# Packed weight loads and another order of the products ahead of the attention loop, in a two-layer Perceiver kernel on eight cores

### What does this kernel compute?

```python
def _L0_xattn_ref(hidden_q, kv_c, Wq, w_kc_q, w_kc_kv, W_qr, W_kr, Wo):
    q_hk = (hidden_q @ Wq.T).reshape(b, s, H, K)             # H=16, K=128
    q_big = jnp.einsum('bshk,hkq->bshq', q_hk, w_kc_q)       # q=192
    kv_rope = kv_c * cos[None] + _rotate_half(kv_c) * sin[None]
    q_r = jnp.einsum('bshq,hqr->bhsr', q_big, W_qr)          # r=64
    k_r = jnp.einsum('bld,hdr->bhlr', kv_rope, W_kr)         # l=1601, d=64
    scores = jnp.einsum('bhsr,bhlr->bhsl', q_r, k_r)
    attn = jax.nn.softmax(scores, axis=-1)
    ctx_c = jnp.einsum('bhsl,bld->bhsd', attn, kv_rope)
    ctx_lat = jnp.einsum('bhsd,hkd->bshk', ctx_c, w_kc_kv)
    return ctx_lat.reshape(b, s, H * K) @ Wo.T

x = x + _L0_xattn_ref(_layernorm(x), ctx_512, ...)           # the change is here
x = x + _L0_attn_ref(_layernorm(x), ...)
x = x + _L0_ffn_ref(_layernorm(x), ...)                      # 16 experts
x = x + _L1_xattn_ref(_layernorm(x), ctx_512, ...)
x = x + _L1_attn_ref(_layernorm(x), ...)                     # a WKV scan
x = x + _L1_ffn_ref(_layernorm(x), ...)                      # 64 experts
```

### Which lines change?

- The host packs the folding, query and key weights into four loads of four heads each (1216 KB), on all 128 partitions. The 192 rows of w_kc_q and W_qr are cut into 128 and 64 in place of 96 and 96.
- The rope table and the first latents, padded with zeros by the host, come in one load of 832 KB, right after x. The second latents come between the third and the fourth pack.
- TensorE takes the first latents' transposes as soon as the norm is out, with the first quarter's (four heads') products between them. The scores start when that quarter's queries are there; the products of the other three quarters stand between the scores. More dummy matmuls stand ahead (14 and 18 in place of 10, then 3 and 2).
- VectorE makes the low part of the first keys out of PSUM, where ScalarE copied them and GpSimd subtracted.
- The second batch's transposes move from key tiles 0, 3, 6, 9 to 3, 5, 8, 10 of unit 0.

```diff
--- before.py
+++ after.py
@@ -30,7 +30,13 @@
...
+PACK = [0]
+for width in (4 * DK, 2 * DK, 4 * RR, 2 * RR, 2 * P, HC * 4 * DK):
+    PACK.append(PACK[-1] + width)
@@ -250,25 +256,20 @@
...
         self.wkckv = sb(first, "wkckv", [DK, HEADS, DC])
         self.wo = sb(first, "wo", [DK, HEADS, HID])
-        self.raw = [sb(first, f"raw{b}", [P, KT, DC]) for b in range(BATCH)]
-        self.table = sb(first, "table", [P, KT, 2, DC // 2])
+        self.front = sb(first, "front", [P, 2, KT * DC])
+        self.raw1 = sb(first, "raw1", [P, KT * DC])
+        self.table = self.front[:, 0, :].rearrange("p (t i f) -> p t i f", t=KT, i=2)
+        self.raw = [t.rearrange("p (t d) -> p t d", t=KT) for t in (self.front[:, 1, :], self.raw1[:, :])]
         self.prod = [sb(first, f"prod{b}", [P, 2, KT, DC]) for b in range(BATCH)]
-        self.kraw = sb(first, "kraw", [DC, KPAD])
-        self.wkr = sb(first, "wkr", [P, PAIRS, P])
         self.AT = sb(first, "AT", [P, PAIRS, DK])
         self.t2 = sb(first, "t2", [DK, HEADS, 2, DC])
         self.qT = sb(first, "qT", [DK, HEADS, TOK])
...
-        self.wqr = sb(first, "wqr", [CC, 2, 2, PAIRS, RR])
...
@@ -278,9 +279,9 @@
...
-        self.bank_at, self.bank_t2 = (bank[0], bank[4]), (bank[1], bank[7])
-        self.bank_q, self.bank_Q = (bank[2], bank[3], bank[5], bank[6]), (bank[4], bank[5], bank[4], bank[5])
-        self.bank_kt = [(bank[6], bank[7], bank[2], bank[3]), (bank[6],) * 4]
+        self.bank_at, self.bank_t2 = ([bank[i][:, cols] for i in (0, 2, 3, 2)] for cols in (slice(0, 2 * P), slice(2 * P, 4 * P)))
+        self.bank_q, self.bank_Q = (bank[2], bank[6], bank[5], bank[6]), (bank[4], bank[7], bank[4], bank[5])
+        self.bank_kt = [(bank[6], bank[7], bank[3], bank[5]), (bank[6],) * 4]
@@ -294,26 +295,11 @@
     def loads(self, sp):
         src = self.core.src
-        sp.wait_ge(self.s_raw0, 1)
-        def latents(b):
-            sp.dma_start(self.raw[b][:, 0:KT - 1, :],
-                         src["ctx"][b, 0:(KT - 1) * P, :].rearrange("(p t) d -> p t d", t=KT - 1)).then_inc(self.s_ctx_in[b], 16)
-            sp.dma_start(self.raw[b][0:KLAST, KT - 1, :], src["ctx"][b, (KT - 1) * P:KEYS, :]).then_inc(self.s_ctx_in[b], 16)
-        sp.dma_start(self.wkcq[:, 0], src["wkcq"][0]).then_inc(self.s_aw[0], 16)
-        sp.dma_start(self.wqr[:, 0], src["wqr"][0]).then_inc(self.s_aw[0], 16)
-        for n in range(2):
-            cols = slice(4 * n * DK, (4 * n + 4) * DK)
-            sp.dma_start(self.wq[:, 0, :, cols], src["wq"][0][:, :, cols]).then_inc(self.s_wq[n], 16)
-        sp.dma_start(self.wkr[:, 0:4], src["wkr"][0]).then_inc(self.s_wkr[0], 16)
-        sp.dma_start(self.table[:], src["rope_table"]).then_inc(self.s_tab, 16)
-        latents(0)
-        sp.dma_start(self.wkcq[:, 1], src["wkcq"][1]).then_inc(self.s_aw[1], 16)
-        sp.dma_start(self.wqr[:, 1], src["wqr"][1]).then_inc(self.s_aw[1], 16)
-        sp.dma_start(self.wkr[:, 4:8], src["wkr"][1]).then_inc(self.s_wkr[1], 16)
-        sp.dma_start(self.wq[:, 1], src["wq"][1]).then_inc(self.s_wq[2], 16)
-        latents(1)
+        sp.dma_start(self.front[:, :, :].rearrange("p i d -> p (i d)"), src["front"]).then_inc(self.s_ctx_in[0], 16)
+        for n in range(3):
+            sp.dma_start(self.pack[n][:, :], src["pack"][n]).then_inc(self.s_pack[n], 16)
+        sp.dma_start(self.raw1[:, :], src["latents1"]).then_inc(self.s_ctx_in[1], 16)
+        sp.dma_start(self.pack[3][:, :], src["pack"][3]).then_inc(self.s_pack[3], 16)
         sp.dma_start(self.wkckv[:], src["wkckv"]).then_inc(self.s_fold, 16)
         sp.dma_start(self.wo[:], src["woT"]).then_inc(self.s_fold, 16)
@@ -332,8 +318,7 @@
...
-        eng.wait_ge(self.s_tab, 16)
+        eng.wait_ge(self.s_ctx_in[b], 16)
         done = self.s_prod[min(part, 1)]
         eng.tensor_tensor(pairs(prod[:, :, 0, :]), pairs(raw[:, :, :]), freq(0, 0, half), ALU.mult).then_inc(done, 1)
         for to, at, i0 in ((0, half, 0), (half, 0, half // 2)):
@@ -360,50 +345,51 @@
...
-    def project_weights(self, pe, hg, j):
+    def project_weights(self, pe, n, j):
         if j == 0:
-            pe.wait_ge(self.s_aw[hg], 32)
-        for cc in range(2):
+            pe.wait_ge(self.s_pack[n], 16)
+            if n == 2:
+                pe.wait_ge(self.s_klo, 3)
+        for part in range(2):
             for k in range(2):
-                last = pe.matmul(self.bank_at[hg][64 * k:64 * k + 64, j * P:(j + 1) * P],
-                                 self.wqr[:, hg, cc, 2 * j + k, :], self.wkcq[:, hg, cc, 2 * j + k, :],
-                                 start=(cc == 0), stop=(cc == 1))
-        if j == 3:
+                rows, at = (slice(64 * k, 64 * k + CB), j) if part else (slice(0, P), 2 * j + k)
+                wkcq = self.pack[n][rows, PACK[part] + at * DK:PACK[part] + (at + 1) * DK]
+                wqr = self.pack[n][rows, PACK[2 + part] + at * RR:PACK[2 + part] + (at + 1) * RR]
+                last = pe.matmul(self.bank_at[n][64 * k:64 * k + 64, j * P:(j + 1) * P], wqr, wkcq,
+                                 start=(part == 0), stop=(part == 1))
+        if j == 1:
             last.then_inc(self.s_at, 1)
-    def key_weights(self, pe, hg, part):
-        if part == 0:
-            pe.wait_ge(self.s_wkr[hg], 16)
-            pe.wait_ge(self.s_ats, hg + 1)
-            if hg:
-                pe.wait_ge(self.s_kraw, 4)
-        for j in (2 * part, 2 * part + 1):
-            last = pe.matmul(self.bank_t2[hg][:, j * P:(j + 1) * P], self.AT[:, 4 * hg + j, :], self.wkr[:, 4 * hg + j, :],
-                             start=True, stop=True)
+    def key_weights(self, pe, n):
+        pe.wait_ge(self.s_ats, n + 1)
+        for j in range(2):
+            last = pe.matmul(self.bank_t2[n][:, j * P:(j + 1) * P], self.AT[:, 2 * n + j, :],
+                             self.pack[n][:, PACK[4] + j * P:PACK[4] + (j + 1) * P], start=True, stop=True)
+        last.then_inc(self.s_t2, 1)
+    def heads_queries(self, pe, n, part, xT):
+        if part == 0 and n in (1, 2):
+            pe.wait_ge(self.s_klo, 1 if n == 1 else 4)
+        for i in (2 * part, 2 * part + 1):
+            for c in range(HC):
+                at = PACK[5] + (4 * c + i) * DK
+                last = pe.matmul(self.bank_q[n][:, i * P:(i + 1) * P], self.pack[n][:, at:at + DK],
+                                 xT[:, c, :], start=(c == 0), stop=(c == HC - 1))
         if part:
-            last.then_inc(self.s_t2, 1)
-    def heads_queries(self, pe, n, i, xT):
-        h = 4 * n + i
-        if i == 0:
-            pe.wait_ge(self.s_wq[min(n, 2)], 16)
-            if n == 3:
-                pe.wait_ge(self.s_kraw, 4)
-        for c in range(HC):
-            last = pe.matmul(self.bank_q[n][:, i * P:(i + 1) * P], self.wq[:, h // 8, c, h % 8 * DK:(h % 8 + 1) * DK],
-                             xT[:, c, :], start=(c == 0), stop=(c == HC - 1))
-        if i == 3:
             last.then_inc(self.s_q, 1)
     def latent_queries(self, pe, n, part):
         if part == 0:
             pe.wait_ge(self.s_qs, n + 1)
-            pe.wait_ge(self.s_t2s, n // 2 + 1)
+            pe.wait_ge(self.s_t2s, n + 1)
+            if n == 1:
+                pe.wait_ge(self.s_klo, 2)
         for i in (2 * part, 2 * part + 1):
             h = 4 * n + i
             last = pe.matmul(self.bank_Q[n][:, i * P:(i + 1) * P], self.t2[:, h, :, :].rearrange("p a d -> p (a d)"),
@@ -412,38 +398,68 @@
...
     def weights_tensor(self, pe, norm, norm_banks):
+        project, keys, heads, latent = self.project_weights, self.key_weights, self.heads_queries, self.latent_queries
         pe.wait_ge(self.core.s_idle, 1)
-        self.core.keep_warm(pe, self.bank_q[0], 10)
+        self.core.keep_warm(pe, self.bank_q[0], 14)
         pe.wait_ge(self.core.s_ident, 1)
         norm.tensor(pe, norm_banks)
-        for j in range(4):
-            self.project_weights(pe, 0, j)
+        self.core.keep_warm(pe, self.bank_q[0], 18)
         norm.wait_out(pe)
-        for i in range(4):
-            self.heads_queries(pe, 0, i, norm.xT)
+        for g in range(2):
+            self.keys_tensor(pe, 0, g)
+        self.core.keep_warm(pe, self.bank_q[0], 3)
+        for j in range(2):
+            project(pe, 0, j)
+        for g in range(2, 4):
+            self.keys_tensor(pe, 0, g)
         for part in range(2):
-            self.key_weights(pe, 0, part)
-        for i in range(4):
-            self.heads_queries(pe, 1, i, norm.xT)
-        for n in range(2):
-            for part in range(2):
-                self.latent_queries(pe, n, part)
-        for g in range(4):
-            self.keys_tensor(pe, 0, g)
+            heads(pe, 0, part, norm.xT)
+        keys(pe, 0)
+        self.core.keep_warm(pe, self.bank_Q[0], 2)
+        for part in range(2):
+            latent(pe, 0, part)
         pe.wait_ge(self.s_ones, 2)
+        pe.wait_ge(self.s_khi, 4)
+        pe.wait_ge(self.s_Qlo, 1)
+        self.score(pe, 0, 0)
+        self.score(pe, 0, 1)
```

(157 more changed lines are left out.)

### What did one profiled run look like?

How to read it: one execution, slowest core, us unless ns; L and a number is a source line. 1 busy time by engine, 2 the same in 40 slices (tenths; PEclk the granted TensorE clock), 3 DMA queues, 4 the chain that set the end, 5 groups by cost and what they waited for, 6 DMA issues and landing times.

```text
span 256.3 us, 5185 instructions; the slowest of 8 cores (253.5 to 256.3 us)
## 1 busy us (share of the span) xinstructions
PE 233.8 (91%) x1645; PEld 180.3 (70%) x1650; DVE 158.3 (62%) x322; ACT 97.1 (38%) x179; POOL 134.0 (52%) x126
## 2 busy tenths in 40 slices
PE   6497997999999999999997989998999889899985
PEld 2496794665565556666674989986559478899984
DVE  3007776643557554485495798873548868976773
ACT  2035456655344345330131643451303035445330
POOL 4707890759579679740655279930014406434540
PEclk9779999999999999999999999999999999999999
DMA  5999970003999980000000003799960000087000
GB/s 116 279 275 313 367 231 4 0 4 127 299 313 320 345 288 0 0 3 0 0 3 3 3 0 124 260 345 311 320 244 3 0 1 3 0 265 291 3 0 20
DMA packets 7029, 35.12 MB, mean 137 GB/s; under 512 B 1180, under 2 KB 1756, under 8 KB 4764
## 3 DMA queue, kind: packets, MB, share of 16 engines
q1 hardware_dynamic: 7004, 34.80, 42.4%
HBM read 34.66 MB, written 0.13 MB: 136 GB/s over the span
## 4 chain that ended last, share of the span: by engine, by line
PE 67%; DVE 13%; issue 7%; DMA 5%; POOL 2%; SPq 2%; ACT 2%; DVEq 1%; ACTq 0%; POOLq 0%
PE bank L1246 14%; PE bank L525 9%; PE bank L1272 8%; PE bank L477 6%; DMA la_raw<-in_ctx 5%; PE bank L493 4%; PE bank L96 4%; PE bank L498 4%; DVE la_nm L737 3%; DVE S L1381 2%; PE bank L467 2%; DVE Hlo L1311 1%; PE bank L983 1%; PE bank L557 1%; PE bank L544 1%
## 5 line engine op out<-in xcount | busy, mean ns | idle before, releaser
L737 DVE TENSOR_REDUCE la_nm<-bank 128x1 f32<-128x400 f32 x64 | 35.1, 572 | 26.8 <-PE bank L477 26.0
L1298 POOL TENSOR_TENSOR down_low<-ring,down_high 128x1024 fp32r<-128x1024 f32 (+1 forms) x14 | 33.3, 2383 | 32.7 <-ACT down_high L1290 32.7
L1246 PE MATMUL bank<-xT,ring 128*128 128x128 f32 (+1 forms) x408 | 48.5, 276 | 1.2 <-DVE S L1381 1.2
L1246 PEld LDWEIGHTS bank<-xT,ring 128*128 128x128 f32 (+1 forms) x408 | 46.8, 191 | 1.8 <-issue 1.5
L703 ACT ACTIVATE la_PT<-bank 128x512 f32<-128x512 f32 x48 | 27.7, 597 | 29.3 <-PE bank L498 21.9
L782 POOL TENSOR_TENSOR la_PS<-la_PS,la_PT 128x1024 f32<-128x1024 f32 x12 | 28.5, 2372 | 11.5 <-ACT la_PT L703 10.8
L477 PE MATMUL bank<-la_KThi,la_Q 128*128 128x400 f32 x64 | 23.4, 391 | 2.6 <-DVE la_nm L737 2.1
L1311 DVE TENSOR_TENSOR Hlo<-H,Hhi 128x512 fp32r<-128x512 f32 (+1 forms) x14 | 22.6, 1616 | 1.5 <-ACT Hhi L1306 1.4
L96 PE MATMUL bank<-idle 128*128 128x512 bf16 x79 | 21.1, 410 | 2.2 <-DVE idle L716 1.9
L525 PE MATMUL bank<-la_PT,la_KV 128*64 128x256 f32 x192 | 23.0, 384 | 0.0
L186 POOL TENSOR_TENSOR ln_root<-ln_var,minus_half 128x1 f32<-128x1 f32 x7 | 3.9, 559 | 35.3 <-DVE ln_var L166 22.2
(11 more groups left out here) (246 smaller groups left out, 430.4 us busy)
## 6 DMA issues: line engine op xcount, KB each, us to landing
ring<-in_f_stream SPq DMA_DIRECT2D x13, 1536.0 KB, 12.0
la_wo<-in_woT SPq DMA_DIRECT2D x1, 2048.0 KB, 24.3
la_wkcq<-in_wkcq SPq DMA_DIRECT2D x2, 768.0 KB, 10.1
ring<-in_f_stream SPq DMA_DIRECT2D x1, 1152.0 KB, 7.5
la_wq<-in_wq SPq DMA_DIRECT2D x2, 512.0 KB, 9.9
la_wq<-in_wq SPq DMA_DIRECT2D x1, 1024.0 KB, 18.4
la_wqr<-in_wqr SPq DMA_DIRECT2D x2, 384.0 KB, 11.8
la_raw<-in_ctx SPq DMA_DIRECT2D x2, 384.0 KB
```

Source lines behind the costliest of these rows:

```text
L737: dve.tensor_reduce(self.nm[:, k, c:c + 1], self.psS[i % 2][:, 0:min(b, KEYS) - a], AX.X, ALU.max).then_inc(self.s_mx, 1)
L1246: last = pe.matmul(bank[g % 2][0:rows, i * P:(i + 1) * P], self.weight(g, i, k, c, rows), xT[:, c, :], start=(c == 0), stop=(c == HC - 1))
L1298: pool.tensor_tensor(self.ring.low[n % 3][:, 0:tiles, :], self.ring.down(n)[:, 0:tiles, :], self.ring.high[n % 3][:, 0:tiles, :].bitcast(F ...
```

### How fast was the old version?

| | |
|---|---|
| time, two runs | 257.22 and 261.95 us (median 259.59) |
| the profiled execution's own time | 257.86 us |
| its span on the slowest core; all cores | 256.3 us; 253.5 to 256.3 us |
| granted TensorE clock, mean of each core | 0.986 to 0.993 |
| busy: PE, PEld, DVE, ACT, POOL | 91%, 70%, 62%, 38%, 52% |
| the chain that ended last, by engine | PE 67%, DVE 13%, issue 7%, DMA 5% |
| `la_raw<-in_ctx` on that chain | 12.12 us from 6.84 us on (5% of the span) |

### Faster or slower?

The kernel now needs 1.7% more time.

The changed kernel takes 262.94 us (median of 11 runs, 262.27 at the fastest), the kernel before 259.06 us (10 runs). The ratio is 1.0172, with a 95% interval of 1.0139 to 1.0206: it is 1.7% slower, some 4.4 us. The ratio leaves out the executions of either kernel in which one die ran slower than the other, so it is not the quotient of the two medians; by it the kernel before takes some 258.5 us. The range on record ended at 262.5 us and the likeliest case was no change, so the prediction was wrong.

What follows compares the result with a forecast made beforehand. TensorE was taken to bound the kernel from its first product: shift at 24.84 + 12.9 - 3.3 + 3.5 + 1 = 39 us, 1 us later, with up to 1 us recovered in unit 0; forecast 259.0 us, range 255.5 to 262.5 us.

Steps and rivals of the forecast that it cites:

- the likeliest case: Whole kernel: a time within 2% of the kernel before, chance 0.75.
- TensorE bounds the front: From its first product on TensorE sets the pace; what counts is whether the shift, at 37.72 us before, comes earlier.
- The first score comes at 21.5 us: Ahead of the attention loop: first score at 21.5 us instead of 24.84 us.
- the gain of 3.3 us: Up to the first score: 3.3 us won by its coming at 21.5 us instead of 24.84 us.
- With dummies and early latents TensorE should stay at 2.4 GHz and save about 5 us: Folding, queries and keys ahead of the loop: 2.4 GHz instead of mostly 1.2 GHz, saving about 5 us.
- A third quarter among the scores costs 3.5 us: First score to shift: three quarters of products among the scores instead of two, adding 3.5 us to 12.9 us.
- Two waits of about 1 us together appear: Among the scores: waits for the second quarter's low part before score 8 and the last quarter's queries, about 1 us together.
- The moved transposes may recover up to 1 us: In unit 0, behind the shift: later places for the second batch's transposes may win back up to 1 us.
- The strongest way to a slower kernel was late loads: At the start: 832 KB load and first pack some 4 us later, first score gains nothing, time about 264 us.

### Why was the prediction wrong?

The main cause of the slower kernel: the new order lets TensorE work on one quarter of the heads alone ahead of the first score. It then stands idle for 1.64 us while ScalarE and VectorE copy and split that quarter's queries, and behind this idle time the granted clock falls from 1.00 to 0.50 (1.2 GHz) on some of the cores. Both delay the shift, the four small products that open the attention loop once the maxima of all 16 first scores are there. Dummy matmuls in the wait took 2.5 us off (262.94 to 260.44 us); real work in it, the second quarter's folding, took the time to 258.76 us, level with the kernel before (ratio 1.0016, 0.9996 to 1.0036). So of the 1.7%, about 4.4 us, the clock is some 2.5 us, the wait itself some 1.5 us, and what remains can't be told from zero.

The Trainium skill (page "TensorE: Matmul & The Clock Gate", section "Part 1: The HAM clock gate (the "warmup" mystery)") says that "the default state is throttled, and activity releases the throttle"; this case agrees, with 0.50 behind the idle stretch (25.4 to 27.5 us on the slowest core) and 0.93 and then 1.00 in the unbroken work that follows. On four other cores the clock stayed at 1.00 behind the same idle stretch.

Step by step:

- *TensorE bounds the front, and the time follows the moment of the shift, the products that open the loop.* Right. From the shift to the end the changed kernel took 217.4 to 217.8 us on every core; the cores differ by their shift, which lies between 40.4 and 42.9 us.
- *The first score comes at 21.5 us.* Right: 21.2 to 22.3 us. But the gain of 3.3 us was reckoned against the slowest core of before, at 24.84 us; over the eight cores the first score of before lay at 21.8 to 24.8 us, and the gain was 2.0 us on average.
- *With dummies and early latents TensorE should stay at 2.4 GHz and save about 5 us.* This step failed, and its clock alone cost the 2.5 us that dummies in the wait took off. The clock did not stay: it was kept up to the first score and lost behind the wait just ahead of it, for which no dummies were placed. In 11 executions of the changed kernel, with 88 core spans, the 50 with a lower mean clock had a median of 259.7 us and reached 261.9 us; the 38 with a held clock lay between 257.7 and 258.6 us. Each execution had a core whose clock fell, and such a core set the time. A fall made the stretch from first score to shift 1.5 us longer in the profiled execution, and 3 us longer on three cores of the one with the second batch's transposes put back. Why one core falls and another holds is not shown. The size was too large as well: folding eight heads took 3.68 us, mostly at 1.2 GHz, and takes 2 x 1.54 us now, a quarter's queries 3.19 us then and 2.00 us now, together 1.8 us. That the first score came at its forecast time all the same was in part luck.
- *A third quarter among the scores costs 3.5 us, on top of the old 12.9 us from first score to shift.* Too little. Counted from start to start, the stretch with a held clock (19.1 us, core 0) has 4.7 us of scores, 0.95 us of waiting and 13.4 us for three quarters, 4.5 us each. The old 12.9 us (core 2) were 4.7 us of scores, 0.2 us of waiting and 8.0 us for two quarters, 4.0 us each: the forecast took 5.5 us for the scores and so too little for a quarter. The other 0.5 us come with the change: a quarter's folding, cut into 128 and 64 rows in place of 96 and 96, takes 1.5 us instead of 1.2 us, and its queries 1.8 instead of 1.6 us. The stretch was to be 17.4 us and is 19.1 us with a held clock, 20.6 us on the slowest core of the profiled execution, where it fell. So that core's shift, forecast at 39 us, came at 42.9 us: 0.8 us by a later first score, 1.7 us by the dearer stretch and 1.5 us by the clock.
- *Two waits of about 1 us together appear.* Nearly: 0.95 us for the last quarter's queries, and next to nothing ahead of the ninth score.
- *The moved transposes may recover up to 1 us.* Right: with them put back, the stretch behind the shift was 218.5 to 218.6 us on seven cores, some 1 us longer than the 217.4 to 217.8 us of the changed kernel.
- *The strongest way to a slower kernel was late loads.* It was not what happened. TensorE waited for no pack in the profiled execution, and with the same loads but two quarters of products ahead of the scores the kernel took 258.82 us (ratio 1.0021). The latents landed 8.1 us after their issue, at about 9.6 us on the slowest core instead of 8 us, and were roped by GpSimd at 15.6 us, as forecast (15.5 us).

Behind these stands one error of method: the chain from load to first score was followed, when TensorE has nearly the same work up to the shift in both orders. The shift moves by when that work begins (11.4 to 12.5 us instead of 9.1 to 10.7 us), by what TensorE waits, by its clock, and by the dearer quarters. An earlier first score is no gain in itself.

Of the later start little shows in the time. With the second quarter's folding in the wait the shift still came 2.4 us later than before (38.9 and 36.5 us, average over the cores); 1.2 us of this came back behind the shift, and the slowest cores, 257.0 and 256.8 us on average, differed less than the mean ones, 256.5 and 255.6 us.

What is open: whether loads with the weights ahead of the latents would let the packed kernel begin sooner and beat the kernel before. That was not tried.

### What carries over to other kernels?

Where one engine bounds a stretch, add up its work, its idle time and its clock to the point that sets the end, and not the latency of the first item. A chain of product, copy, split and next product needs a second independent item to alternate with: with two quarters in flight TensorE waited for nothing ahead of the first score, with one it waited 0.45 us and then 1.64 us. Dummy matmuls hold the clock where they stand, so each remaining idle stretch has to be looked at, on every core, since the slowest one sets the time.

### What was not expected of the hardware?

The clock fell after an idle stretch of 1.64 us (with 0.45 us idle ahead of it and 1.13 us of work between) on some cores and not on others in the same execution, with the same instructions: 4 of 8 in the profiled one. On the slowest core it fell only when the engine had been at work again for over 1.65 us, so the slow products were not the ones next to the gap. With the second batch's transposes put back, one core of that execution fell as the idle stretch ended, and three kept the low clock so long that 3 us were lost instead of 1.5 us. Without the dummies behind the norm TensorE idled 5.5 us, the clock was 0.50 behind that, and the kernel took 264.97 us.
